# Ten transpositions of the identity first, the second half of batch 0's keys from rounded halves, and the last down product in column halves

### Which function is being tuned?

```python
def xattn(x, context, Wq, Wk, Wv, Wo, bo):              # 8 heads of 64, D = 256
    q, k, v = (split_heads(t) for t in (x @ Wq, context @ Wk, context @ Wv))
    attn = softmax(einsum('bhid,bhjd->bhij', q, k) * scale)
    return merge_heads(einsum('bhij,bhjd->bhid', attn, v)) @ Wo + bo

def ffn(x, norm_g, norm_b, slot_g, slot_b, scale, slot_embeds, Wg, bg, Wu, bu, Wd, bd):
    x = layernorm(x, norm_g, norm_b)
    se = layernorm(slot_embeds, slot_g, slot_b) * scale
    logits = einsum('bnd,esd->bnes', x, se)
    dispatch, combine = softmax over n, softmax over (e, s)
    slots = einsum('bnd,bnes->besd', x, dispatch)
    gate = gelu(einsum('besd,edf->besf', slots, Wg) + bg)
    up = einsum('besd,edf->besf', slots, Wu) + bu
    eout = einsum('besf,efo->beso', gate * up, Wd) + bd
    return einsum('bns,bso->bno', combine, eout)

# x: (16, 112, 256), ctx: (16, 375, 256), float32; 16 experts of 64 slots, F = 512
x = x + xattn(layernorm(x), ctx, ...)
x = x + ffn(layernorm(x), ...)
```

### Which lines change?

TensorE transposes the identity ten times instead of three ahead of the first key product (the semaphore that lets the transfers go on is still raised after the third). The second contraction chunk of batch 0's four key blocks is made from rounded halves, added to the float32 product of the first chunk; for this, halves of the context of batch 0 and of Wk are made chunk by chunk, those of the first chunk by GpSimd, those of the second by VectorE, and the low half of batch 1's context goes from VectorE to GpSimd. The last expert's down product is made in two halves of 128 columns in two banks, and its bias addition and the two last combine products are cut in the same way. The orders of all engines, the banks and the movers of the products change up to the first experts; in the diff the lists TURNS, ACT_MOVES and DVE_MOVES, which follow those orders, and the later part of each order are left out.

```diff
     s_c_hi, s_c_lo = pair_of_sems("ctx_hi"), pair_of_sems("ctx_lo")
+    s_c0_hi, s_c0_lo = [sem(f"ctx0_{c}_hi") for c in range(DC)], [sem(f"ctx0_{c}_lo") for c in range(DC)]
+    s_wk_hi, s_wk_lo = [sem(f"Wk_{c}_hi") for c in range(DC)], [sem(f"Wk_{c}_lo") for c in range(DC)]
     s_x_st, s_x_mv, s_x_ve, s_x_rs = sem("x_stats"), sem("x_meanvar"), sem("x_veps"), sem("x_rstd")
...
+    def columns_of(half):
+        return slice(half * (D // 2), half * (D // 2) + D // 2)
...
         def first_keys(c, i):
 
-            if i == 0:
-                pe.wait_ge(s_ctx_in[c], 16)
-                pe.wait_ge(s_k_in[c], 16)
-            dst = take_turn("k", 0, i) if c == 0 else turn_bank("k", 0, i)
-            mm = pe.matmul(dst[:, 0:MP], w_s[WK][:, c, i * P:i * P + P], cT[0][:, c, :], start=c == 0, stop=c == DC - 1)
-            if c == DC - 1:
-                mm.then_inc(s_made, 1)
+            cut = slice(i * P, i * P + P)
+            if c == 0:
+                pe.wait_ge(s_ctx_in[0], 16)
+                pe.wait_ge(s_k_in[0], 16)
+                pe.matmul(take_turn("k", 0, i)[:, 0:MP], w_s[WK][:, 0, cut], cT[0][:, 0, :], start=True, stop=False)
+                return
+            pe.wait_ge(s_c0_lo[1], 1)
+            pe.wait_ge(s_wk_lo[1], 1)
+            product(turn_bank("k", 0, i)[:, 0:MP], [
+                (ww[WK][:, 0, 1, cut], ww[WK][:, 1, 1, cut], cT_hi[0][:, 1, :], cT_lo[0][:, 1, :])], first=False
+                ).then_inc(s_made, 1)
 
...
         def project_k(i):
             pe.wait_ge(s_c_lo[1], 1)
-            pe.wait_ge(s_w_lo[WK], 1)
+            for c in range(DC):
+                pe.wait_ge(s_wk_lo[c], 1)
             cut = slice(i * P, i * P + P)
             product(take_turn("k", 1, i)[:, 0:MP], [
                 (ww[WK][:, 0, c, cut], ww[WK][:, 1, c, cut], cT_hi[1][:, c, :], cT_lo[1][:, c, :]) for c in range(DC)]
                 ).then_inc(s_made, 1)
 
         def project_v(b, t):
-            pe.wait_ge(s_c_lo[b], 1)
+            for lo_ready in (s_c0_lo if b == 0 else s_c_lo[1:]):
+                pe.wait_ge(lo_ready, 1)
             pe.wait_ge(s_w_lo[WV], 1)
...
+        def down_last(half):
+
+            e = E - 1
+            pe.wait_ge(s_hid, E)
+            if half == 1:
+                for b in range(B):
+                    pe.wait_ge(s_eo[b], e)
+            for f in range(FC):
+                first = 2 * PIECE + f * D + half * (D // 2)
+                mm = pe.matmul(bank(DOWN_BANKS[1 - half])[:, 0:D // 2], hid[:, e % 2, f, :],
+                               wraw[:, e % RING, first:first + D // 2], start=f == 0, stop=f == FC - 1)
+            mm.then_inc(s_dn_t, 1)
+
+        def combine_last(b, half):
+            pe.wait_ge(s_eo[b], E + half)
+            k, cut = EP - 1, columns_of(half)
+            mm = pe.matmul(bank(OUT_BANKS[b], N)[:, cut], cmb[:, b, k, :], eo[:, b, k % 2, cut],
+                           start=False, stop=half == 1)
+            if half == 1:
+                mm.then_inc(s_cb[b], 1)
+
...
-        warm_up(3)
+        warm_up(10)
         first_keys(0, 0)
         first_keys(0, 1)
-        first_keys(1, 0)
-        first_keys(1, 1)
         first_keys(0, 2)
         first_keys(0, 3)
+        first_keys(1, 0)
         transpose_x()
+        first_keys(1, 1)
         first_keys(1, 2)
         first_keys(1, 3)
         project_q(0)
-        project_k(2)
+        project_q(1)
+        project_k(1)
         scores(0, 0)
         scores(0, 1)
-        project_k(1)
-        project_q(1)
-        project_k(0)
+        project_v(0, 0)
+        project_k(3)
+        project_k(2)
         scores(0, 2)
         project_v(1, 1)
         scores(0, 3)
+        project_k(0)
         project_v(0, 2)
-        project_v(1, 2)
         scores(1, 0)
-        project_k(3)
-        scores(1, 1)
         transpose_probs(0, 0)
         transpose_probs(0, 1)
+        project_v(0, 1)
+        scores(1, 1)
+        project_v(1, 2)
+        scores(1, 2)
+        transpose_probs(0, 4)
+        transpose_probs(0, 3)
+        transpose_probs(0, 5)
         transpose_probs(0, 2)
-        project_v(0, 1)
-        scores(1, 2)
         scores(1, 3)
         project_v(1, 0)
-        transpose_probs(0, 5)
-        project_v(0, 0)
+        attend_values(0, 0)
+        transpose_probs(1, 0)
         transpose_probs(1, 1)
-        transpose_probs(1, 0)
+        attend_values(0, 1)
         transpose_probs(1, 2)
-        attend_values(0, 0)
-        transpose_probs(0, 3)
-        transpose_probs(0, 4)
-        transpose_embeddings(1)
+        transpose_probs(1, 5)
+        transpose_probs(1, 4)
         project_out(0, 0)
-        attend_values(0, 1)
-        transpose_probs(1, 4)
+        attend_values(1, 0)
         transpose_probs(1, 3)
         project_out(0, 1)
-        transpose_probs(1, 5)
+        project_out(1, 0)
+        attend_values(1, 1)
+        transpose_embeddings(1)
         transpose_embeddings(0)
-        attend_values(1, 0)
-        attend_values(1, 1)
-        project_out(1, 0)
         project_out(1, 1)
         transpose_x2(0)
+        transpose_embeddings(3)
         transpose_embeddings(2)
-        transpose_embeddings(3)
         route_logits(0, 0)
         route_logits(0, 1)
         transpose_x2(1)
@@ -597,18 +629,18 @@
         transpose_dispatch(0, 0)
         transpose_maxima(0)
         transpose_dispatch(0, 1)
+        gather_slots(0, 0)
         spread_rowmax(0)
-        gather_slots(0, 0)
         gather_slots(0, 1)
...
-        down(E - 1)
-        for b in range(B):
-            combine(b, EP - 1)
+        for half in range(2):
+            down_last(half)
+        for half in range(2):
+            for b in range(B):
+                combine_last(b, half)
 
...
+        def first_context_hi(c):
+            act.wait_ge(s_ctx_in[c], 16)
+            copy(cT_hi[0][:, c, :], cT[0][:, c, :]).then_inc(s_c0_hi[c], 1)
+
+        def key_weight_hi(c):
+            act.wait_ge(s_k_in[c], 16)
+            copy(ww[WK][:, 0, c, :], w_s[WK][:, c, :]).then_inc(s_wk_hi[c], 1)
 
...
-        context_hi(0)
-        weight_hi(WK)
-        move_keys(0, 0)
-        move_keys(0, 1)
+        first_context_hi(0)
+        key_weight_hi(0)
+        key_weight_hi(1)
+        first_context_hi(1)
+        move_x()
         context_hi(1)
-        move_x()
         weight_hi(WV)
         move_keys(0, 3)
-        move_queries(0)
+        move_keys(1, 1)
+        exps(0, 0)
+        exps(0, 1)
         move_keys(1, 2)
-        exps(0, 0)
-        move_queries(1)
-        exps(0, 1)
-        move_keys(1, 0)
         move_values(1, 1)
         exps(0, 2)
+        move_keys(1, 0)
+        move_values(0, 2)
         exps(0, 3)
-        move_keys(1, 3)
+        move_probs(0, 0)
         exps(1, 0)
+        move_values(0, 1)
         exps(1, 1)
-        move_values(0, 1)
+        move_probs(0, 3)
         exps(1, 2)
-        move_probs(0, 5)
         exps(1, 3)
+        down_hi(0)
         move_probs(1, 0)
-        move_probs(1, 1)
-        down_hi(0)
-        move_probs(0, 3)
+        move_attended(0, 1)
+        move_probs(1, 2)
+        move_probs(1, 5)
+        move_attended(1, 0)
+        move_attended(1, 1)
...
+        def first_context_lo(c):
+            dve.wait_ge(s_c0_hi[c], 1)
+            lower(cT_lo[0][:, c, :], cT[0][:, c, :], cT_hi[0][:, c, :]).then_inc(s_c0_lo[c], 1)
+
+        def key_weight_lo(c):
+            dve.wait_ge(s_wk_hi[c], 1)
+            lower(ww[WK][:, 1, c, :], w_s[WK][:, c, :], ww[WK][:, 0, c, :]).then_inc(s_wk_lo[c], 1)
+
...
+        def outputs_last(half):
+            e, cut = E - 1, columns_of(half)
+            dve.wait_ge(s_dn_t, E + half)
+            dve.wait_ge(s_bd_row[e % RING], 16 * (e // RING + 1))
+            for b in range(B):
+                need(dve, s_cb[b], e // 2 - 1)
+                dve.tensor_tensor(eo_at(e, b)[:, cut], bank(DOWN_BANKS[1 - half])[rows_of(b), 0:D // 2],
+                                  bd_row[rows_of(b), e % RING, cut], ALU.add).then_inc(s_eo[b], 1)
+
         ones_row()
         statistics_x()
-        context_lo(0)
-        weight_lo(WK)
+        key_weight_lo(1)
+        first_context_lo(1)
         norm_x()
-        context_lo(1)
+        move_keys(0, 0)
+        move_keys(0, 1)
         move_keys(0, 2)
+        move_queries(0)
         weight_lo(WV)
+        move_queries(1)
         embedding_statistics(0)
         pair_max(0, 0)
         embedding_statistics(2)
-        move_keys(1, 1)
         pair_max(0, 1)
         embedding_statistics(4)
         pair_inv(0, 0)
+        move_keys(1, 3)
         embedding_statistics(6)
         pair_max(0, 2)
+        pair_inv(0, 1)
+        move_values(0, 0)
         embedding_variance()
+        pair_inv(0, 2)
         pair_max(0, 3)
-        move_values(0, 2)
-        pair_inv(0, 1)
-        move_values(1, 2)
         pair_max(1, 0)
-        pair_inv(0, 2)
+        move_probs(0, 1)
         pair_inv(0, 3)
         pair_max(1, 1)
-        move_probs(0, 1)
```

(138 more changed lines are left out.)

### What does the profiler show before the change?

One profiled execution on the slowest core, in us unless ns is written; L12 is line 12 of the kernel. 1 busy time (PEld: TensorE's weight loads), 2 busy tenths in 40 slices (PEclk: granted clock), 3 DMA queues, 4 the chain that ended last, 5 costly groups with the idle time before them and its releaser, 6 DMA issues.

```text
span 169.3 us, 3666 instructions; the slowest of 8 cores (167.4 to 169.3 us)
## 1 busy us (share of the span) xinstructions
PE 155.3 (92%) x1151; PEld 134.2 (79%) x1151; DVE 91.2 (54%) x218; ACT 80.3 (47%) x198; POOL 63.5 (37%) x88
## 2 busy tenths in 40 slices
PE   2699969999999968989999999999999999999982
PEld 1257736568888967548999999999999999999960
DVE  0266196576326547882656534768366263653542
ACT  3066166356631467677462526454563446543300
POOL 1011046789711134394032055425534455245000
PEclk9999999999999999999999999999999999999998
DMA  4989857930078995000009789999989996870001
GB/s 100 243 244 208 270 178 229 286 133 2 4 221 257 335 263 136 4 2 0 2 4 308 243 294 348 312 292 303 337 309 277 265 317 203 307 328 8 0 0 56
DMA packets 6578, 32.28 MB, mean 191 GB/s; under 512 B 736, under 2 KB 3392, under 8 KB 4384
## 3 DMA queue, kind: packets, MB, share of 16 engines
q1 hardware_dynamic: 6272, 31.53, 59.5%
q10 hardware_dynamic: 288, 0.52, 0.9%
HBM read 31.82 MB, written 0.23 MB: 189 GB/s over the span
## 4 chain that ended last, share of the span: by engine, by line
PE 79%; DMA 11%; DVE 5%; issue 2%; ACT 1%; DVEq 0%; ACTq 0%; SPq 0%
PE banks L493 34%; PE banks L310 7%; PE banks L311 6%; PE banks L312 6%; DMA se_in<-in_slot_embeds 5%; PE banks L534 4%; DMA Wq_s<-in_Wq 4%; PE banks L448 3%; PE banks L403 3%; PE banks L476 3%; PE banks L416 3%; PE banks L370 3%; DMA ctxT<-in_ctxT 2%; PE banks L427 2%; PE banks L395 1%
## 5 line engine op out<-in xcount | busy, mean ns | idle before, releaser
L493 PE MATMUL banks<-slots,weights_raw 128*128 128x128 f32 x512 | 60.0, 275 | 0.3 <-issue 0.3
L493 PEld LDWEIGHTS banks<-slots,weights_raw 128*128 128x128 f32 x512 | 59.1, 192 | 1.3 <-issue 0.9
L1194 POOL TENSOR_TENSOR down_halves<-weights_raw,down_halves 128x512 fp32r<-128x512 f32 x30 | 37.6, 1275 | 50.5 <-ACT down_halves L642 50.5
L1004 DVE SCALAR_TENSOR_TENSOR hidden<-banks,col_in,gate 128x128 f32<-128x128 f32 x64 | 18.0, 345 | 24.7 <-PE banks L493 24.7
L728 ACT ACTIVATE gate<-banks,col_in 128x128 f32<-128x128 f32 x64 | 18.4, 368 | 13.1 <-PE banks L493 13.1
L642 ACT ACTIVATE hidden_hi<-hidden 128x512 fp32r<-128x512 f32 x15 | 9.4, 630 | 29.0 <-DVE hidden L1004 29.0
L310 PE MATMUL banks<-down_halves,hidden_hi 128*128 128x256 f32 x60 | 18.2, 303 | 0.0
L312 PE MATMUL banks<-down_halves,hidden_lo 128*128 128x256 f32 x60 | 16.9, 282 | 0.0
L311 PE MATMUL banks<-down_halves,hidden_hi 128*128 128x256 f32 x60 | 16.9, 282 | 0.0
L825 DVE TENSOR_TENSOR hidden_lo<-hidden,hidden_hi 128x512 fp32r<-128x512 f32 x15 | 10.4, 692 | 10.0 <-ACT hidden_hi L642 9.9
L642 ACT ACTIVATE down_halves<-weights_raw 128x1024 fp32r<-128x1024 f32 x15 | 15.7, 1044 | 0.0
(11 more groups left out here) (116 smaller groups left out, 218.7 us busy)
## 6 DMA issues: line engine op xcount, KB each, us to landing
weights_raw<-in_experts SPq DMA_DIRECT2D x16, 1536.0 KB, 9.8
bd_row<-in_bd SPq DMA_DIRECT2D x16, 128.0 KB, 10.3
se_in<-in_slot_embeds SPq DMA_DIRECT2D x1, 1024.0 KB, 8.8
w_raw<-in_Wk ACTq DMA_DIRECT2D x2, 256.0 KB, 4.7
Wq_s<-in_Wq SPq DMA_DIRECT2D x1, 512.0 KB, 6.6
w_raw<-in_Wv SPq DMA_DIRECT2D x1, 512.0 KB, 6.1
Wo_s<-in_Wo SPq DMA_DIRECT2D x1, 512.0 KB, 9.1
ctxT<-in_ctxT SPq DMA_DIRECT2D x2, 188.0 KB, 4.6
```

The source lines that it names most:

```text
L493: mm = pe.matmul(dst[:, f * R:f * R + R], wraw[:, e % RING, first:first + P], expert_slots(c, e), start=c == 0, stop=c == DC - 1)
L1004: done = dve.scalar_tensor_tensor(out=hid[:, e % 2, f, :], in0=bank(GATE_UP_BANKS[UP])[:, f * R:f * R + R], scalar=bias_of(e, UP, f), in1= ...
L1194: done = pool.tensor_tensor(wd[:, e % DOWN_RING, 1, part], source, raw(wd[:, e % DOWN_RING, 0, part]), ALU.subtract)
```

### How fast was the old version?

| | |
|---|---|
| time, median of 3 runs | 172.65 us (170.72 to 191.76) |
| time of the profiled execution | 170.84 us |
| its span on the slowest core | 169.3 us (cores: 167.4 to 169.3) |
| TensorE products, busy | 155.3 us, 92% of the span |
| VectorE, ScalarE, GpSimd, busy | 91.2, 80.3, 63.5 us |
| chain that ended last | TensorE 79%, DMA 11%, VectorE 5%, issue 2%, ScalarE 1% |
| granted TensorE clock, mean | 0.996 on core 0 |

### What happened to the run time?

New time over old: 0.985, so faster.

The changed kernel takes 167.91 us (median of 5 runs, 167.26 to 168.22), the kernel before 170.72 us over 5 runs, the three told of above among them; the ratio is 0.985, 95% interval 0.981 to 0.989. The change makes the kernel faster by 2.8 us. (Runs in which cores of one die ran at a granted clock of 0.82 to 0.84 and which took 189 to 195 us, and single ones over 1.5% above the fastest of their kernel, are left out of every ratio and comparison here.)

A forecast was written before the change was run, and what follows sets the result against it. The prediction took TensorE, busy 92% of the span, as the bound. 170.8 less 2.0 at the start and 0.4 at the end gave 168.4 us undisturbed; with scatter it said 168.7 us, 80% range 166.6 to 171.2.

The forecast's parts named there:

- the gain lies only in the first 24 us and at the last products: Whole kernel: TensorE hardly waits after 23.35 us until the end, so the change must win in the first 24 us and last few.
- The ten transpositions cost nothing: At the start: the seven more transpositions, 0.29 us each, end near 4.9 us, within the 2.55 us wait for Wk.
- They bring the fast pace forward: At the first key products: the seven more transpositions should bring forward TensorE's fast pace, reached only near 12 us before.
- Queries start at 12.2 us: After the second chunk's key products, put at 9.5 to 12.2 us: queries start near 12.2 us, not 14.88.
- a saving from 3.6 to 2.1 us: Second chunk's four key products: they fall from about 3.6 us (half slow, half fast) to about 2.1 us if fast.
- A wait for the exponentials behind the late embeddings: Third score product: it waits for exponentials at about 23.3 us, and TensorE may idle 1 to 2 us there.
- The gain claimed at this point: Before the third score product: one key block (1.0 us) and one value block (1.4 us) made earlier, 2.4 us won.
- The orders give some back: Softmax waits: the new orders may give back some of the 2.4 us won, so 2.0 us is kept.
- the way to a slower kernel that the forecast named: Between 24 and 60 us: GpSimd and VectorE fall behind, starving TensorE by 4 us or more; time about 173 us.
- The end: After the last down product: half the bias-addition waiting and combine products overlaps its second half, about 0.4 us won.

### Why was the prediction right on the time, and where its steps missed?

The forecast was 168.7 us (166.6 to 171.2), and 167.91 us was measured. The direction held. That the gain lies only in the first 24 us and at the last products did not hold: a stage with removable waits and the issue of the output were left out, and three of the steps at the start were wrong. That the total came within 0.8 us is in part luck, as the sum at the end of this section shows.

**Main cause.** The new orders of the engines' work, with the banks and movers that follow them, make the kernel faster, more than the new arithmetic does. With the orders alone (three transpositions, float32 keys, last down product whole) the kernel takes 168.86 us against 171.00 us for the kernel before on the same chip, ratio 0.988 (0.983 to 0.993): 2.1 us, against 2.8 us for the whole change. The mean of the eight cores' spans is 167.8 us before, 165.8 us with the orders alone and 165.0 us with the whole change. By the traces, as means of eight cores, the orders shorten the way from the first key product to the first query product from 8.9 to 7.6 us, and that from the last routing logits to the last down product by 1.0 us. The first of these is probably in part the traced execution's own: in another execution the same old order of this stretch took 8.2 us.

**The ten transpositions cost nothing: right. They bring the fast pace forward: wrong.** They take 2.37 us, 0.24 us each instead of the 0.29 us taken from three, and end at 4.3 us, before Wk lands on any core. But the key products behind them run as before, at 0.63 us for a hardware matmul from start to start, twice the 0.32 us that the same matmul takes later. That is the ratio of the two levels of TensorE's clock, 1.2 and 2.4 GHz. The granted clock of the profile reads 1.00 in both stretches, so the pace has to be read from the rows. With three transpositions the eight matmuls of the first chunk were busy for 4.88 us, with ten for 4.87 us. Between the last transposition and the first product TensorE stood idle for 0.8 to 2.9 us, and the pace rose about 3 to 6 us after the first product with either number. The Trainium skill, "TensorE: Matmul & The Clock Gate", section "What's actually happening", says that the array runs at 1.2 or at 2.4 GHz and at which is set by how busy it has recently been. The two paces in this trace agree with the two levels.

**Queries start at 12.2 us: wrong by 1.1 us.** They start at 13.3 us on average. The step took the start of the first key product from one core (5.36 us); over the eight cores it is 6.1 us before and 6.0 us after, between 5.1 and 7.2 us. On the four cores where it comes by 5.6 us the queries start at 11.8 to 13.1 us, 12.6 us on average. The step also took a saving from 3.6 to 2.1 us to the rounded halves. With the second chunk put back to float32 in the new order, the queries come 0.5 us later, not 1.5 us, because most of its eight matmuls are at the fast pace by then (the last six take 1.91 us on the slowest core). At that pace a float32 product takes 0.63 us and one from halves 0.51 us. The Trainium skill, "FP8 and Floating Point Precision", section "TensorE Precision Notes", counts true FP32 as four passes through the array. By that, as an estimate, three passes of halves should take three quarters of the time; the trace has four fifths, and the measurement decides.

What moved the queries forward was the order. The four products of the first chunk now stand together, so none waits for the context's second chunk (0.4 us on the slowest core before, 1.4 and 1.0 us on two others), and x is transposed early enough that its copy is ready (0.39 us on the slowest core before). Between the first key product and the first query product TensorE's waits come to 0.5 us on the mean core before and to under 0.1 us with the orders alone. The rest of the difference goes with how long the slow pace lasts, 5.3 us after the first key product before and 3.9 us with the orders alone. It lasted 4.4 us in another execution of the old order, so at most a part of this is the order's, and no run separates that part.

**A late key copy: not in the sum.** Before, two of eight cores, 0 (the slowest) and 4, waited 1.5 and 1.3 us for a key block that VectorE copied only behind the statistics of the late embeddings and the first maxima. With the orders alone no such wait is left on any core. An earlier copy by itself did not win the time: with only this copy put ahead of the statistics in the kernel before, all eight cores waited 1.6 us for the second half of the queries instead, and the ratio to before was 1.007 (1.002 to 1.012). The new order also has VectorE copy both halves of the queries ahead of the statistics, and ScalarE that key block ahead of the exponentials; no run tests these two moves by themselves.

**A wait for the exponentials behind the late embeddings, 1 to 2 us at 23.3 us: hardly occurred.** One core of eight waits 0.4 us, the others not at all. On the slowest core the first pair's exponentials end at 23.15 us and the third scores start at 24.26 us, since TensorE is later than the forecast had it. The gain claimed at this point, 2.4 us for a key block and a value block, was wrongly made up: before the third scores both orders make three key blocks of batch 1. The new one has a value block more, 1.4 us, and is 0.8 us earlier. That is 2.2 us, close to the claim by luck, and up to 0.7 us of it may belong to the one traced execution before.

**The orders give some back: right, 0.3 us.** The forecast kept 0.4 us for it. For the same products, the stretch from the third scores to the last logits is 0.3 us longer. VectorE and GpSimd did not fall behind, which was the way to a slower kernel that the forecast named; the only wait of TensorE in this stretch, 1.3 us for batch 1's routing input, is the one of before.

**The routing stage was not in the sum: 0.9 us.** Before, TensorE waited twice, 0.40 and 0.52 us, for the diagonal of row maxima. After, a slot product stands ahead of the first of these, and VectorE has other moves. With this stage put back into its old orders, banks and movers in the changed kernel, both waits were back on the six cores whose granted clock was 0.99 or more, and the way to the last down product was 0.7 us longer. The lead gained earlier had not removed them.

**The end: right.** 0.4 us was forecast. The last addition ends 4.12 us after the start of the last down product, instead of 4.47 us, and with the product whole again the 0.81 us wait for the bias additions and the 4.47 us are back; that kernel took 168.35 us, and the mean of its spans is 165.5 us against 165.0 us.

**Behind the last addition: not in the sum, 0.4 us.** From there to the end of the span it takes 2.80 us before and 2.41 us after on the mean core, 0.2 us less on the slowest. SyncE's two issues of the output span 1.19 us before and 0.82 us after. With the orders alone they span 0.81 us, so it isn't the cut down product that does this. Why SyncE gets to the second issue sooner, no run tells.

The sum was 2.4 us, the measured gain 2.8 us. The parts were 2.0 us at the start, 0.4 us at the end, and nothing for the routing stage and the output. By the two traces the start gives 1.9 us (2.2 less 0.3), the routing stage 0.9, the end 0.4 and the output 0.4, which is 3.6 us on the mean core. But that execution before was a long one, 168.4 us on the mean core against 167.7 us in 22 others. Against those the mean core gains 2.7 us, which leaves an estimated 1.2 us for the start if the excess lies there: too much was put there and nothing on two other places, and the two errors nearly cancelled.

Two more things stay open. The 0.2 us between three and ten transpositions is within what the landing of Wk moves from core to core. And why the pace rises sooner on some cores than on others, from about 3 to about 6 us after the first product, no run here tells.

### What carries over to other kernels?

When a dominant engine is over 90% busy, list its waits on several cores, the slowest first, and price each: here 1.5, 0.9, 0.8 and 0.4 us. All four waits went, three of them by the order of work alone, but removing the 0.8 us wait by cutting the product won only 0.4 us. A trace is one execution: over the executions of the kernel before, the mean of the eight cores' spans moved by 1.1 us and the time of the slowest core by 2.8 us, so the mean separates small effects that the time does not. An instruction put earlier in an in-order queue takes its own wait with it: copying one key block ahead of the maxima removed a wait of 1.5 us on two cores and made one of 1.6 us on all, so what stands behind it must be checked too. Whether dummy products bring a faster start is seen in the pace of the real products behind them (here unchanged), not in the granted clock.

### What did the runs show of the hardware that was not expected?

The granted clock of the profile read 1.00 from the start, while float32 matmuls of 376 columns took 0.63 us from start to start until 8 to 13 us and 0.32 us from then on. Ten transpositions (2.37 us of work) with a gap of 0.8 to 2.9 us behind them changed nothing in this.

GpSimd took 1.78 us to subtract 128x752 elements that VectorE had done in 0.94 us; no core's TensorE waits for that tile after the change.
